# Pairing the vector engine's edge additions and evictions in a graph attention layer

**Profiler page.** How to read it: one execution, slowest core, us unless ns; L and a number is a source line. 1 busy time by engine, 2 the same in 40 slices (tenths; PEclk the granted TensorE clock), 3 DMA queues, 4 the chain that set the end, 5 groups by cost and what they waited for, 6 DMA issues and landing times.

```text
span 662.7 us, 12628 instructions
## 1 busy us (share of the span) xinstructions
PE 535.2 (81%) x2474; PEld 414.5 (63%) x2475; DVE 489.4 (74%) x1833; ACT 382.5 (58%) x655; POOL 438.6 (66%) x334
## 2 busy tenths in 40 slices
PE   2789999999999999500599889888787786778784
PEld 2568888777767667300387668667666665656663
DVE  2896999999999999799786666664646564556452
ACT  0655777777777667203034556666665766676663
POOL 6777777777777772000036676787788868878787
PEclk9997999999999999855699999998999999999988
DMA  7665667676769997400079998999999999999998
GB/s 208 185 189 189 199 201 232 199 229 204 214 209 323 317 304 252 135 0 0 32 245 330 394 349 274 353 321 359 289 339 337 334 330 339 329 320 342 338 334 276
DMA packets 137224, 171.54 MB, mean 259 GB/s; under 512 B 10080, under 2 KB 123768, under 8 KB 137186
## 3 DMA queue, kind: packets, MB, share of 16 engines
q10 hardware_dynamic: 91344, 90.23, 41.9%
q1 hardware_dynamic: 32994, 42.70, 20.2%
q0 software_dynamic: 12848, 38.20, 17.9%
HBM read 111.50 MB, written 59.60 MB: 258 GB/s over the span
## 4 chain that ended last, share of the span: by engine, by line
PE 48%; DVE 15%; issue 9%; ACT 8%; POOL 7%; DMA 5%; DVEq 4%; ACTq 2%; POOLq 0%; SPq 0%
PE bank L712 21%; PE bank L795 19%; PE bank L702 6%; ACT arena L569 5%; DVE spread L1170 5%; POOL arena L431 5%; ACT bank L545 3%; DVEq L1174 2%; POOL p_keep L418 2%; DMA arena<-in_x_dram,idx 2%; DVEq L1170 1%; DVE p_keep L985 1%; DVE arena L969 1%; DMA p_spill<-p_keep 1%; ACTq L572 1%
## 5 line engine op out<-in xcount | busy, mean ns | idle before, releaser
L795 PE MATMUL bank<-p_keep,spread 128*128 x1172 | 275.7, 389 | 52.8 <-DVE spread L1170 44.5
L431 POOL TENSOR_TENSOR arena<-arena 128x1024 f32<-128x1024 f32 x96 | 224.8, 2352 | 141.2 <-ACT arena L569 140.6
L1170 DVE TENSOR_SCALAR spread<-bank,rel,wgt 128x128 f32<-128x128 f32 x586 | 195.5, 402 | 132.0 <-PE bank L795 72.3
L795 PEld LDWEIGHTS bank<-p_keep,spread 128*128 128x128 f32 x1172 | 218.4, 192 | 110.9 <-issue 83.4
L712 PE MATMUL bank<-w_all,arena 128*128 128x264 f32 (+1 forms) x784 | 209.7, 391 | 0.0
L569 ACT ACTIVATE arena<-bank 128x1024 f32<-128x1024 f32 x97 | 99.3, 1023 | 145.5 <-PE bank L795 128.1
L418 POOL DMA_INDIRECT p_keep<-in_x_dram,idx x124 | 119.6, 965 | 38.9 <-issue 28.9
L712 PEld LDWEIGHTS bank<-w_all,arena 128*128 128x128 f32 (+1 forms) x784 | 135.3, 193 | 13.7 <-issue 0.3
L545 ACT ACTIVATE bank<-zero 128x1024 f32<-128x1024 f32 x98 | 100.5, 1026 | 3.0
L702 PE MATMUL bank<-ident,arena 128*128 128x128 f32 x392 | 80.4, 288 | 13.0 <-DVE arena L969 12.9
L702 PEld LDWEIGHTS bank<-ident,arena 128*128 128x128 f32 x392 | 47.8, 143 | 57.4 <-DVE arena L969 34.4
(11 more groups left out here) (193 smaller groups left out, 161.3 us busy)
## 6 DMA issues: line engine op xcount, KB each, us to landing
out_dram<-arena ACTq DMA_DIRECT2D x97, 512.0 KB, 4.5
arena<-in_x_dram ACTq DMA_DIRECT2D x73, 512.0 KB, 5.5
arena<-in_edge_attr_dram SPq DMA_DIRECT2D x48, 512.0 KB, 4.4
arena<-in_x_dram POOLq DMA_DIRECT2D x24, 512.0 KB, 6.0
p_spill<-p_keep SPq DMA_DIRECT2D x16, 512.0 KB, 3.9
p_keep<-p_spill SPq DMA_DIRECT2D x16, 512.0 KB, 5.6
p_keep<-in_x_dram,idx POOLq DMA_INDIRECT x124, 3.8
arena<-in_x_dram,idx POOLq DMA_INDIRECT x72, 4.8
```

The lines of the kernel that those rows point to most:

```text
L431: pool.tensor_tensor(yout[:, slot, :, :], yout[:, slot, :, :], xin[:, slot, :, :], ALU.add).then_inc(summed, 1)
L795: nc.tensor.matmul(places[:, bass.ds(place, T)], spread[:, k0 + k, :], p_rows[:, bass.ds(p_at, T)], start=False, stop=True, skip_group_che ...
L1170: v.tensor_scalar(spread[:, k, :], bank[:, 7, P:2 * P], rel[:, bass.ds(s0 + k, 1)], wgt[:, bass.ds(s0 + k, 1)], ALU.is_equal, ALU.mult).th ...
```

**Old kernel.**

| what | us |
|---|---|
| median of 3 runs (lowest to highest) | 662.81 (662.63 to 663.61) |
| the profiled execution's own time | 664.38 |
| its span in the profile | 662.7 |
| busy in the span: PE, DVE, ACT, POOL | 535.2, 489.4, 382.5, 438.6 |
| busy in 200 to 240 us: PE, DVE, ACT, POOL | 39.27, 39.08, 28.33, 30.54 |
| POOL instructions in 200 to 240 us | 32 |
| granted PE clock in 200 to 240 us | 1.00 |
| L712, matmuls of `multiply`, busy for 196 tiles | 209.7 |
| L702, transposes of `turn`, busy for 196 tiles | 80.4 |
| L985, evictions of 128x256: x196, mean 411 ns | 80.5 |
| L969, additions of 128x256: x196, mean 405 ns | 79.4 |
| L984, evictions of 128x8: x196, mean 156 ns | 30.6 |
| L963, measuring, from both buffers: x196 | 80.9 |

**Reference program.**

```python
h = jnp.maximum(_layernorm(x, axis=-1), 0.0)
# in _L0_gnn_ref(h, edge_attr_256, W_fc, b_fc, Q, Wg, bg, src, dst):
msg = jax.nn.relu(src_embedding[src_idx] + edge_embedding)
p = msg @ W_fc.T + b_fc
scores = p @ Q.T / TEMP
smax = jax.ops.segment_max(scores, dst_idx, num_segments=N_NODES)
w = jnp.exp(scores - smax[dst_idx])
denom = jax.ops.segment_sum(w, dst_idx, num_segments=N_NODES)
alpha = w / jnp.maximum(denom[dst_idx], 1e-09)
pooled = jnp.stack([jax.ops.segment_sum(alpha[:, h:h + 1] * p, dst_idx, num_segments=N_NODES) for h in range(N_HEADS)], axis=1)
mean_p = jax.ops.segment_sum(p, dst_idx, num_segments=N_NODES) / jnp.maximum(deg, 1.0)[:, None]
gate = jax.nn.softmax(mean_p @ Wg.T + bg, axis=-1)
predict = jax.nn.sigmoid(jnp.einsum('nh,nht->nt', gate, pooled))
# and outside it
x = x + predict
```

**Patch.** DVE adds the edge rows of two tiles in one instruction, in every even round, and evicts the logits of two tiles in one instruction and the products of two tiles in another, in every odd round. The bias is read twice by a broadcast. The last pair, whose second tile has 40 rows, is evicted in four instructions. The counters `added` and `p_out` rise once for each pair, so their waits count pairs. All lags after the normalization grow by one round. With the hunks that only renumber the waits of the loads, spills, `turn`, `multiply` and the transposes behind them left out, the diff is:

```diff
-ADD_LAG, TURN_LAG, RELU_LAG, MUL_LAG, OUT_LAG = 1, 2, 3, 4, 6
+ADD_LAG, TURN_LAG, RELU_LAG, MUL_LAG, OUT_LAG = 2, 3, 4, 5, 7
...
@@ -962,27 +962,36 @@
                 dve.wait_ge(gathered[m], 16 * (t // BODY) + 16)
                 v.bn_stats(stats[0:n, m, :], x_row(t)).then_inc(stats_done, 1)
 
-            def add_edge(t):
-                n, q = rows_of(t), (t // 4) % 4
-                dve.wait_ge(ln_done, t + 1)
+            def add_two_edges(t):
+                q = (t // 4) % 4
+                dve.wait_ge(ln_done, t + 2)
                 dve.wait_ge(ea_in[q], 16 * (t // BODY) + 16 + (16 if t // 4 == QUADS - 1 else 0))
-                v.tensor_tensor(u[0:n, t % 4, :], u[0:n, t % 4, :], ea[0:n, t % BODY, :], ALU.add).then_inc(added, 1)
-
-            def evict(t):
-                n = rows_of(t)
+                two = u[:, t % 4:t % 4 + 2, :]
+                v.tensor_tensor(two, two, ea[:, t % BODY:t % BODY + 2, :], ALU.add).then_inc(added, 1)
+
+            def evict_two(t):
+                b = 2 + t % 4
                 if t < RING:
-                    to = p_keep[:, t, :]
+                    slot = t
                 else:
                     slot = RING + (t - RING) % STAGE
-                    to = p_keep[:, slot, :]
                     if t >= RING + STAGE:
                         dve.wait_ge(spilled[(slot - RING) // 4], 16 * ((t - RING) // STAGE) + 16)
-                    if n < P:
-                        v.memset(to, 0.0).then_inc(padded, 1)
-                        dve.wait_ge(padded, 1)
-                dve.wait_ge(multiplied, t + 1)
-                v.tensor_tensor(logits[0:n, t, :], bank[0:n, 2 + t % 4, T:NT], bias[0:n, T:NT], ALU.add)
-                v.tensor_tensor(to[0:n], bank[0:n, 2 + t % 4, 0:T], bias[0:n, 0:T], ALU.add).then_inc(p_out, 1)
+                if t + 2 < TILES:
+                    dve.wait_ge(multiplied, t + 2)
+                    v.tensor_tensor(logits[:, t:t + 2, :], bank[:, b:b + 2, T:NT],
+                                    bias[:, T:NT].unsqueeze(1).broadcast_to([P, 2, K]), ALU.add)
+                    v.tensor_tensor(p_keep[:, slot:slot + 2, :], bank[:, b:b + 2, 0:T],
+                                    bias[:, 0:T].unsqueeze(1).broadcast_to([P, 2, T]), ALU.add).then_inc(p_out, 1)
+                else:
+                    v.memset(p_keep[:, slot + 1, :], 0.0).then_inc(padded, 1)
+                    dve.wait_ge(multiplied, t + 2)
+                    v.tensor_tensor(logits[:, t, :], bank[:, b, T:NT], bias[:, T:NT], ALU.add)
+                    v.tensor_tensor(logits[0:LAST, t + 1, :], bank[0:LAST, b + 1, T:NT], bias[0:LAST, T:NT], ALU.add)
+                    v.tensor_tensor(p_keep[:, slot, :], bank[:, b, 0:T], bias[:, 0:T], ALU.add)
+                    dve.wait_ge(padded, 1)
+                    v.tensor_tensor(p_keep[0:LAST, slot + 1, :], bank[0:LAST, b + 1, 0:T], bias[0:LAST, 0:T], ALU.add
+                                    ).then_inc(p_out, 1)
 
             def collect(t):
                 dve.wait_ge(stats_done, t + 4)
@@ -1001,10 +1010,10 @@
             for k in range(-LEAD, TILES + OUT_LAG):
                 if k + LEAD < TILES:
                     measure(k + LEAD)
-                if 0 <= k - ADD_LAG < TILES:
-                    add_edge(k - ADD_LAG)
-                if 0 <= k - OUT_LAG:
-                    evict(k - OUT_LAG)
+                if k % 2 == 0 and 0 <= k - ADD_LAG < TILES:
+                    add_two_edges(k - ADD_LAG)
+                if k % 2 and 0 <= k - OUT_LAG:
+                    evict_two(k - OUT_LAG)
                 if (k + LEAD) % 4 == 3 and k + LEAD < TILES:
                     collect(k + LEAD - 3)
                 if (k + LEAD) % 4 == 1 and 0 <= k + LEAD - 5 < TILES:
```

More of the change, by code:

```diff
@@ L64, in gnn_layer @@
     TURNS_IN = (0, 1, 6)
-    assert RING % 4 == 0 and SPILL % STAGE == 0 and SPILL <= RING and TILES % 4 == 0
+    assert RING % 4 == 0 and SPILL % STAGE == 0 and SPILL <= RING and TILES % 4 == 0 and ADD_LAG % 2 == 0 and OUT_LAG % 2
     GROUP = 4
@@ L293, in load_ea @@
                 if quad >= 4:
-                    sp.wait_ge(added, 4 * quad - BODY + 4)
+                    sp.wait_ge(added, (4 * quad - BODY + 4) // 2)
                 to = ea[:, 4 * (quad % 4):4 * (quad % 4) + 4, :]
@@ L303, in spill @@
                 half = (n4 // 4) % 2
-                sp.wait_ge(p_out, RING + n4 + 4)
+                sp.wait_ge(p_out, (RING + n4 + 4) // 2)
                 sp.dma_start(scratch[n4 // 4 * P:(n4 // 4 + 1) * P, :],
@@ L697, in turn @@
                 n = rows_of(t)
-                pe.wait_ge(added, t + 1)
+                pe.wait_ge(added, t // 2 + 1)
                 if t >= len(TURNS_IN):
@@ L709, in multiply @@
                 if t >= 4:
-                    pe.wait_ge(p_out, t - 4 + 1)
+                    pe.wait_ge(p_out, (t - 4) // 2 + 1)
                 for c in range(KD):
@@ L737, in _ @@
                     sum_tiles(1)
-            pe.wait_ge(p_out, TILES)
+            pe.wait_ge(p_out, TILES // 2)
             for k in range(K):
```

**Outcome.** Run time went up by 1.4%.

The changed kernel takes 673.29 us (median of 10 runs, 671.49 to 680.78); the kernel before, timed beside it, 664.04 us (median of 10). The ratio is 1.0135, 95% interval 1.0095 to 1.0175: about 9 us lost. The one run at 680.78 us had a lower granted clock than the others and is left out of the ratio.

What follows compares the result with a forecast made beforehand. The gathers were taken to bound the edge stage; -0.7 + 0.3 + 1.1 + 0.4 = +1.1 us at its end, less 0.2 for PE slack, gave 663.7 us, range 661.6 to 665.0.

Steps and rivals of the forecast that it cites:

- The gathers bound the stage and DVE's gain turns into waiting: Edge stage: POOL starts a gather every 1.25 us, DVE needs 1.20 us a tile; nearly all its saving becomes waiting.
- up to 0.12: Edge stage, DVE: three pairings in two tiles save up to 0.12 us a tile, 23 us over 196.
- does not wait for DVE: Edge stage, POOL: it starts a gather every 1.25 us, 23 starts from 224.4 to 252.0, without waiting for DVE.
- still end at 252.0: Edge stage: with DVE cheaper, the last gather still starts at 252.0 us and lands at about 257.2.
- The drain: Edge stage behind the last gather: PE sets the pace, about 1.1 us a tile; stage end +1.1 us in sum.
- earlier measuring: Last tile of the edge stage: DVE can catch up with the last gather by at most some 0.7 us.
- the pair addition: Drain of the edge stage: adding two tiles at once holds tile 187 back, +0.3 us.
- the extra round: Drain of the edge stage: one more round of lag leaves PE one more tile to do, +1.1 us.
- the last pair: Drain of the edge stage: the last pair's products are evicted after both multiplications, +0.4 us.
- slack that PE might find: Drain of the edge stage: 0.2 us taken off the sum for slack PE may find.
- The later stages move along unchanged: Behind the edge stage: the softmax and node stages shift in time but do not change.
- strongest way to the faster side: Last gather lands near 256, DVE gains 1.9 us instead of 0.7, PE's drain gaps close: 661.3 us; faster had chance 0.15.

**Why the prediction was wrong.**

It said 663.7 us, 0.9 us over the 662.81 us then known of the kernel before, and within 0.2% as the likeliest outcome; the kernel took 673.29 us, 1.35% more than the kernel before.

The main cause: DVE additions with both inputs in SBUF hold back GpSimd's gathers, which are the stage's real pace. A gather that starts while such an addition runs is longer by what is left of the addition, less about 0.13 us; below, a gather of over 1.0 us, where the median is 0.947 us, is called held. With the additions paired and DVE running faster, the gathers' instructions took 8.2 us more in all (197.0 against 188.8 us), and the last of the 196 gathers started at 260.0 us instead of 252.0. When the same paired additions, just as long, took their second input from PSUM from tile 64 on (and the output lacked the edge rows of these tiles), no gather after them lasted over 0.958 us (1.482 us in the changed kernel), the last one started at 252.0 us again, and the kernel took 664.56 us, 1.0005 times the kernel before.

- **The gathers bound the stage and DVE's gain turns into waiting: right.** DVE went from 1.20 to 1.10 us a tile, 0.10 us of the forecast "up to 0.12" (0.07 us for each of the three pairings in two tiles), and its waits for gathered rows rose from 3.3 to 25.7 us.
- **The step that failed: that starting a gather "does not wait for DVE", so that the gathers "still end at 252.0".** The rows read were 23 gathers from 224.4 on, a stretch in which none lasted over 0.982 us. The whole line in the same profile has a longest of 1.221 us, at 0.947 in the median, and of its 17 gathers over 1.0 us after the first 20 us, 16 had started under a running addition. The coupling was in the trace before, at some 3 us in total, and I had taken the gathers for independent because no semaphore ties a gather to the DVE instructions that run beside it.
- **The drain, forecast at 1.1 us behind the last gather, took 2.0 us: the terms behind the last measuring were right in sum, the term in front of it was wrong.** Forecast were -0.7 us of earlier measuring, then 0.3 us for the pair addition, 1.1 us for the extra round and 0.4 us for the last pair, 1.8 us together; 0.2 us were taken off for slack that PE might find. From the last tile's measuring to the softmax stage the kernel before took 13.7 us and the changed one 15.4: 1.7 us more. The kernel before with the longer lags alone took 14.8 us there (and 663.95 us in all), so the extra round makes 1.1 us of it; how the other 0.6 us splits is not shown. The 0.7 us did not come but turned into a loss of 0.4: the last tile's measuring began 6.3 us after its gather's start, where it had been 5.9, because the tile two ahead of it landed late and held DVE until 264.00 us. Without the hold, with the additions' second input in PSUM, it began 5.7 us after it, and the softmax stage 1.5 us later than in the kernel before. So the drain's miss of 0.9 us is small beside the 8.0 us of the gathers.
- **The later stages move along unchanged: right for the softmax stage, while the node stage was 1.6 us shorter in the one trace after.** Its first and its last matmul start 326.5 us apart there, 328.1 us in the trace before, and 326.0 to 331.2 us over the traces of the experiments, without a pattern that I could explain. As far as these traces show, it is scatter.
- **The chances: the slower side had been priced only by the drain.** That DVE could slow POOL was no rival in the prediction. The range had a slip of its own: its lower end, 661.6 us, lay above the 661.3 us that the prediction gave for its strongest way to the faster side.

How the halves of the change share the loss: with only the evictions paired the kernel took 667.88 us (1.0049 times the kernel before), with only the additions paired 669.34 us (1.0077). In the first, 47 gathers were held, by 0.13 us on average; in the second 20, by 0.35 us; in the whole change 35, by 0.32 us; in the kernel before 16 by additions, by 0.16 us. Longer additions make a hold longer. That a DVE fast enough to wait for the gathers meets their starts more often is argued from these counts and not shown: DVE waited 14.1 and 13.5 us for gathers in the two halves, and the counts are 47 and 20. With two one-tile additions back to back in place of the paired one the kernel took 667.88 us and stays in between.

The Trainium skill, in "SBUF — State Buffer", section "SBUF: two separate sides", describes a pair of ports that VectorE and GpSimd share as an exclusive lock, and says that a VectorE instruction with two SBUF inputs takes it only against a GpSimd instruction that reads SBUF. This case's trace agrees in that a gather waits for the addition's end: one that started 0.01 us into a paired addition lasted 1.48 us instead of 0.95. That the gather counts as such a reader, by the row numbers that this kernel keeps in SBUF, is likely but not shown by a run. The trace differs from the section, which has the first comer hold the pair for its whole instruction, in that a running gather didn't delay an addition that started 0.27 us into it, nor those that started 0.03 to 0.12 us into one, by more than 0.03 us.

"GPSIMD Engine Reference", section "Key points", of the Trainium skill names VectorE instructions with two SBUF inputs as a source of this contention. The runs agree: the additions with one input in PSUM held no gather (24 that started under one lasted at most 0.950 us), nor did the paired evictions, which also have one there (47, at most 0.949 us).

**What to carry to other kernels.**

Where GpSimd issues gathers and sets the pace of a stage, a DVE addition with two SBUF inputs costs it time whenever a gather starts under it, in proportion to what is left of the addition: keep such instructions short or give them an input in PSUM. Merging two of them saves DVE some 0.07 us and can cost the stage more. Only f32 additions were tried here. Before calling an engine's instruction stream independent, compare its longest instruction with its median and look at what ran on the other engines at the long ones. And making faster an engine that is not the limit changes when its instructions fall, not only how long they take: with the evictions alone paired, which hold no gather, the last gather started 3.0 us later.

**What the runs showed that was not expected.**

- An addition harms a gather only if it runs when the gather starts. One gather that started with 0.66 us of an addition left was 0.53 us longer; in the changed kernel 62 additions began 0.03 us or more after a gather's start, and none of these gathers lasted over 0.950 us.
- Additions are not alone in this. In the kernel before with the longer lags, two gathers lasted 1.23 and 1.19 us that had started under a TENSOR_SCALAR of the table building, which compares 128x588 integers and writes f32.
- Pairing only the evictions, which hold no gather themselves, lengthened the gathers by 3.1 us in all through timing alone.
- Two additions one right behind the other sometimes let a waiting gather through between them (1.19 us) and sometimes not (1.54 us), from the same start within 0.01 us.
